# Rearranging the seam between a recurrent block and cross-attention: two weight splits, four filler products, a mean by chunks

### What is the reference?

```
x = x1 + sigmoid(xr2 @ Wfr.T) * (relu(xk2 @ Wfk.T)**2 @ Wfv.T)     # end of the recurrent block
for i in (1, 2):                                                   # 16 heads of width 128
    h = layer_norm(x) * scale_i + offset_i
    q, k, v = h @ wq_i + bq_i, ctx @ wk_i + bk_i, ctx @ wv_i + bv_i
    w = softmax over 128 keys and one bias key of q k^T / sqrt(128)
    x = x + (w v) @ wo_i + bo_i
x = x + gelu(layer_norm(x) @ w_fc1 + b) @ w_fc2 + b
```

### What does the change do?

1. *Recurrent block, PE.* The four filler products and the wait for all of `x2_ready` go. `x2_ready` is handed to the attention part, and the mean of turn 0 waits for it chunk by chunk.
2. *Turn 0.* Two halves (k20.0, k20.1) are made ahead of the mean. Behind the mean stand v20.0 and v20.1 instead of k20's halves; behind the variance k21, v21 and both halves of k22 instead of v20, k21, v21. DVE evicts the values of turn 0 instead of ACT. ACT evicts k21 ahead of the four `h_hi`, and k22 behind them, ahead of the table load for the exponential.
3. *Heads 0 to 15.* They make 14 halves instead of 16: heads 3, 9, 11 and 14 lose theirs, heads 10 and 12 gain one each.
4. *Order of units.* Through 2 and 3 k11 becomes unit 2, qo0 unit 3, v11 unit 4, qo1 unit 5; k12 and v12 are split in heads 3 and 5 (before: 4 and 6), so heads 3 and 5 split two units and heads 4 and 6 one. Some ring slots change.
5. *Turn 1, PE.* Both halves of k26 stand ahead (before: one), and v26.0 alone behind the context of head 15.
6. *Turns 1 and 2, ACT.* The high splits of head 15 (two units) and of head 31 (one unit) move from the end of the head to the turn, between `prob_out` and `context_high` of the last head. DVE's order stays as it is.

```diff
-MADE_IN_TURNS = ((0, 0, 0, 2, 6), (1, 2, 1, 2, 5), (0,) * 5)
-MADE_IN_HEADS = ((1, 2, 2, 1, 1, 1, 1, 1, 1, 1, 0, 1, 0, 1, 1, 1), (1, 2, 1, 0, 1, 1, 1, 1, 0, 0, 1, 0, 0, 0, 2, 2))
+MADE_IN_TURNS = ((2, 0, 0, 2, 6), (2, 1, 1, 2, 5), (0,) * 5)
+MADE_IN_HEADS = ((1, 2, 2, 0, 1, 1, 1, 1, 1, 0, 1, 0, 1, 1, 0, 1), (1, 2, 1, 0, 1, 1, 1, 1, 0, 0, 1, 0, 0, 0, 2, 2))
...
         pe.wait_ge(fr_gate, C)
-        for _ in range(4):
-            nc.tensor.matmul(s.K_B, ones_e, ctx[:, 0, :], start=True, stop=True)
-        pe.wait_ge(x2_ready, C)
...
                 prob_out(n * H - 1)
+                s.split_high(act, "head", n * H - 1)
                 context_high(n * H - 1)
...
-            for u in values_soon(behind_var):
+            for u in values_soon(behind_var) if n else ():
                 s.early_value_out(act, u)
-            if n:
-                keys_out(behind_var)
+            keys = heads_done("k", behind_var)
+            for u in keys if n else keys[:1]:
+                s.key_out(act, u)
             for c in range(C):
-                if c == 2 and n == 0:
-                    keys_out(behind_var)
                 act.wait_ge(scaled, n * C + c + 1)
                 nc.scalar.activation(h[0][:, c, 0:T], cen[:, c, :], ACT.Identity, bias=vec[:, n, 1, c:c + 1]).then_inc(h_hi, 1)
+            if n == 0:
+                for u in keys[1:]:
+                    s.key_out(act, u)
             s.prepare_table(act, ACT.Exp)
...
-            s.split_high(act, "head", g)
+            if g % H < H - 1:
+                s.split_high(act, "head", g)
...
-            for u in heads_done("v", behind_var)[len(values_soon(behind_var)):]:
+            for u in heads_done("v", behind_var)[len(values_soon(behind_var)) if n else 0:]:
                 s.value_out(dve, u)
...
                 if n:
                     pe.wait_ge(x_ready, (n - 1) * C + c + 1)
+                else:
+                    pe.wait_ge(x2_ready, c + 1)
                 mm = nc.tensor.matmul(MEAN_B, ones_e, x[:, c, :], start=c == 0, stop=c == C - 1)
```

More of the change, by code:

```diff
@@ L1155, in tensor, with attention_programs @@
         pe.wait_ge(fr_gate, C)
-        for _ in range(4):
-            nc.tensor.matmul(s.K_B, ones_e, ctx[:, 0, :], start=True, stop=True)
-        pe.wait_ge(x2_ready, C)
-    return bundle("Programs", sync=sync, gpsimd=gpsimd, scalar=scalar, vector=vector, tensor=tensor)
-def attention_programs(nc, s, psum, sb, sem, out):
+    return bundle("Programs", sync=sync, gpsimd=gpsimd, scalar=scalar, vector=vector, tensor=tensor, x2_ready=x2_ready)
+def attention_programs(nc, s, psum, sb, sem, x2_ready, out):
     T = N
@@ L1609, in xattn_kernel @@
         with ExitStack() as stack:
-            att = attention_programs(nc, s, psum, maker(stack, "a_", again), lambda n: sem("a_" + n), out)
+            att = attention_programs(nc, s, psum, maker(stack, "a_", again), lambda n: sem("a_" + n), rec.x2_ready, out)
             if sum(kept) > sum(again):
```

### What did one profiled run look like?

One profiled execution on the slowest core, in us unless ns is written; L12 is line 12 of the kernel. 1 busy time (PEld: TensorE's weight loads), 2 busy tenths in 40 slices (PEclk: granted clock), 3 DMA queues, 4 the chain that ended last, 5 costly groups with the idle time before them and its releaser, 6 DMA issues.

```text
span 426.9 us, 7305 instructions; the slowest of 8 cores (420.3 to 426.9 us)
## 1 busy us (share of the span) xinstructions
PE 408.0 (96%) x2722; PEld 360.1 (84%) x2722; DVE 294.9 (69%) x581; ACT 216.3 (51%) x526; POOL 27.6 (6%) x30
## 2 busy tenths in 40 slices
PE   5999999999997999999999999998999999999996
PEld 4867887766665578888899999987899999989996
DVE  1745279999997547726577776766687787589742
ACT  1515143221232334623767766755777877579631
POOL 0000025323321000000000000000000000000000
PEclk9999999999999899999999999999999999999999
DMA  7999686777758111211226335542143434714401
GB/s 195 330 330 321 210 189 175 203 215 215 213 162 247 53 51 49 98 52 53 96 99 175 121 101 163 173 160 100 49 150 106 143 123 130 239 55 154 142 2 49
DMA packets 20945, 62.87 MB, mean 147 GB/s; under 512 B 2352, under 2 KB 3504, under 8 KB 20912
## 3 DMA queue, kind: packets, MB, share of 16 engines
q1 hardware_dynamic: 20272, 61.91, 46.9%
q10 hardware_dynamic: 640, 0.51, 0.6%
HBM read 61.36 MB, written 1.05 MB: 146 GB/s over the span
## 4 chain that ended last, share of the span: by engine, by line
PE 71%; DVE 13%; DMA 9%; ACT 4%; issue 3%; DVEq 0%; ACTq 0%
PE psum L1498 15%; PE psum L1447 14%; PE psum L959 11%; DMA r_v_rep<-v_home 7%; PE psum L1464 3%; PE psum L441 3%; PE psum L1483 3%; PE psum L410 3%; PE psum L426 3%; PE psum L457 2%; PE psum L968 2%; DVE r_inflow L820 2%; DMA const<-in_const 2%; DVE r_m L830 2%; PE psum L1029 2%
## 5 line engine op out<-in xcount | busy, mean ns | idle before, releaser
L338 DVE TENSOR_TENSOR w_lo<-raw,w_hi 128x1024 fp32r<-128x1024 f32 x60 | 72.6, 1220 | 6.9 <-ACT w_hi L332 3.6
L332 ACT ACTIVATE w_hi<-raw 128x1024 fp32r<-128x1024 f32 x60 | 62.2, 1055 | 0.0
L1447 PE MATMUL psum<-a_h_hi,w_hi 128*128 128x256 f32 (+1 forms) x192 | 57.6, 300 | 2.2 <-DVE a_h_lo L342 1.1
L1498 PE MATMUL psum<-a_c_hi,w_hi 128*128 128x256 f32 x192 | 54.5, 284 | 1.0 <-DVE a_c_lo L342 0.8
L1447 PE MATMUL psum<-a_h_hi,w_lo 128*128 128x256 f32 (+1 forms) x192 | 54.2, 282 | 0.0
L1447 PE MATMUL psum<-a_h_lo,w_hi 128*128 128x256 f32 (+1 forms) x192 | 54.2, 282 | 0.0
L1498 PE MATMUL psum<-a_c_lo,w_hi 128*128 128x256 f32 x192 | 54.1, 282 | 0.0
L1498 PE MATMUL psum<-a_c_hi,w_lo 128*128 128x256 f32 x192 | 53.8, 280 | 0.0
L441 PE MATMUL psum<-r_ctx,whole 128*128 128x256 f32 x160 | 42.4, 396 | 0.0
L1447 PEld LDWEIGHTS psum<-a_h_hi,w_hi 128*128 128x128 f32 x192 | 36.4, 189 | 3.9 <-issue 1.6
L457 PE MATMUL psum<-raw,r_ctx 128*128 128x256 f32 x160 | 39.5, 383 | 0.0
(11 more groups left out here) (181 smaller groups left out, 835.5 us busy)
## 6 DMA issues: line engine op xcount, KB each, us to landing
raw<-in_weights SPq DMA_DIRECT2D x78, 512.0 KB, 4.0
whole<-in_weights SPq DMA_DIRECT2D x18, 512.0 KB, 12.9
r_v_rep<-v_home SPq DMA_DIRECT2D x32, 256.0 KB
x<-in_x SPq DMA_DIRECT2D x1, 512.0 KB, 7.2
r_ctx<-in_ctx SPq DMA_DIRECT2D x1, 512.0 KB, 8.6
v_home<-r_gate SPq DMA_DIRECT2D x4, 128.0 KB
out<-x SPq DMA_DIRECT2D x2, 256.0 KB, 2.1
r_mix<-in_mix SPq DMA_DIRECT2D x1, 320.0 KB, 10.5
```

The source lines that it names most:

```text
L332: nc.scalar.activation(w_high[slot][:, :], raw[slot][:, :], ACT.Copy).then_inc(w_hi, 1)
L338: nc.vector.tensor_tensor(w_low[slot][:, :], raw[slot][:, :], w_high[slot][:, :].bitcast(F32), ALU.subtract).then_inc(w_lo, 1)
L1447: mm = nc.tensor.matmul(dst, wp[a][:, off + c * P:off + c * P + P], src[b][:, c, 0:width], start=c == 0 and i == 0, stop=c == C - 1 and i ...
L1498: mm = nc.tensor.matmul(out_bank(c), wp[a][:, PIECE + c * P:PIECE + c * P + P], src[b][:, :], start=first and c % 2 == 0 and i == 0, stop= ...
```

### How long did it take before?

| | us |
|---|---|
| median of 3 runs | 430.27 (430.04 to 430.77) |
| the profiled execution's own time | 428.64 |
| its span on the slowest core (core 4) | 426.9 |
| spans of the 8 cores | 420.3 to 426.9 |
| PE busy in the span | 408.0 (96%) |
| DVE busy | 294.9 (69%) |
| ACT busy | 216.3 (51%) |

### What did the forecast say?

PE, busy 96% of the span, was taken as the bound. Terms −1.40 − 0.17 + 0.24 + 0.15 = −1.18 took the profiled 428.64 to 427.5 and the median from 430.27 to 429.1 us; range over all 428.2 to 430.7.

### Did it help?

Run time stayed within half a per cent, down by 0.35%.

| | before | after |
|---|---|---|
| median of 21 runs each, side by side | 430.77 us | 429.25 us |
| ratio after / before | | 0.9965 (95% interval 0.9949 to 0.9980) |
| the profiled execution's own time | 428.64 us | 429.46 us |
| its span, core 4 | 426.9 us | 427.7 us |

The changed kernel is faster by 0.35%, 1.5 us (0.9 to 2.2 by the interval). Three of the 42 runs, one before and two after, took 446 us and more (in those two, two cores of one die had a mean granted clock of 0.93), and all ratios here leave such runs out.

A forecast was written before the change was run, and what follows sets the result against it.

The forecast's parts named there:

- Turn 0, −0.17: End of recurrent block and turn 0: centering 0.54 earlier, mostly given back by k22's eviction; query 0 evicted 0.17 us earlier.
- Heads, −1.40: Heads 0 to 15: two halves fewer on PE at 0.70 us each, with at most 0.1 of stall at head 3.
- Turn 1, +0.24: Turn 1: waits at head 14 vanish, but two low splits ahead of c_lo(15) start output 15 0.24 us later.
- Turn 2, +0.15: Turn 2: one unit's split behind prob_out delays c_lo(31), so output 31 starts 0.15 us later.
- At nothing: Removed fillers, the whole wait for x2_ready, order of units 2 to 5 and ring slots: no cost or gain.
- A: Rival, 12%: ACT or DVE sets the heads without a half, 0 instead of −1.40, giving 430.5 us.
- B: Rival, 10%: PE's clock falls behind turn 1's gathered wait, at output 15; costs 1.7, giving 430.8 us.
- C: Rival, 20%: turn 1 gives −0.6 instead of +0.24, or turn 0 its whole 0.54; 428.3 us as the middle.

The follow-up runs named there:

- e4: The changed kernel, with the mean of turn 0 waiting for all four chunks of x at once; one run, 426.98 us.
- n2: The changed kernel, with the eviction of k22 moved from ahead of the table load to behind query 0's eviction; one run, 425.83 us.
- n3: The changed kernel, with DVE's low split of unit 5 moved behind the centering of turn 0; one run, 426.06 us.
- n5: The changed kernel, with head 2's key (k23) evicted behind query 3 instead of ahead of head 2's split; one run, 428.91 us.
- e1: The changed kernel without part 6 (splits of the last heads back at the end of the head); 427.98 us, ratio 0.9982 to the kernel before.
- n1: The changed kernel, with head 15's first high split ahead of prob_out, its second behind, and head 31's ahead; one run, 424.41 us.
- e3: The changed kernel without parts 5 and 6, so parts 1 to 4 alone; ratio 1.0006 to the kernel before.
- e2: The kernel before with part 6 alone (high splits of heads 15 and 31 behind the turn's prob_out); one run, 430.28 us.
- n4: The changed kernel with the edits of n1, n2 and n3 together; 426.28 us, ratio 0.9924 to the kernel before.
- n6: The changed kernel with the edits of n1, n2, n3 and n5 together; ratio 0.9918 to the kernel before.

### Why the prediction came out as it did

The forecast was 429.1; the median is 429.25. That these two are so close is partly luck: the kernel before came out at 430.77 (21 runs), 0.5 above the 430.27 (3 runs) that the forecast started from, and the medians fell by 1.52 and not by 1.17. The test of the mechanism is *w*: the sum was −1.18, and w gives −1.15. But its terms were not all right:

- *Turn 0, −0.17: measured −0.20.* Each link is in the timeline: centering −0.55 (forecast −0.54) with DVE late and not the mean, then the key's 0.36. The mean itself starts 0.49 ahead of the last addition to `x`, where 0.60 was forecast, since k20's 12 products took 1.53 and not 1.42; nothing waited for it. e4, n2 and n3 take out one link each and find it at its size.
- *Heads, −1.40: measured −1.24.* This is the term that was mis-sized. Heads 9, 11 and 14 do last 3.96 to 3.98. Head 3 was named as the exception, with "at most 0.1 of stall"; it stalls 0.20. The reserve was judged and not summed: 0.48 of key and 1.07 of split on ACT are ahead of the query's eviction, and PE has 0.71 less to do. n5 shows it: without the key ahead, 3.96. Two smaller things were left out of the term. The first half of head 22's value, with its bias product, is now made in head 0 and so ahead of score 0, which takes about 0.12 out of b (from score 0 to score 15 PE loads weights for halves 81 times instead of 94: 12 fewer for the two halves, 1 for the bias); and head 2 has a wait of 0.11 ahead of its score, which puts 0.06 back in. That is why b is −1.47 and not −1.40 once head 3 no longer waits.
- *Turn 1, +0.24: measured +0.15.* The mechanism is as forecast: the two low splits directly ahead of `c_lo(15)`, 282.61 − 279.25 = 3.36 from the first high split to it (forecast 3.37), a wait of 1.78 (forecast 1.8), none ahead of output 14. What was too much is the 0.07 by which the second half of k26 was to push the transposes. It was taken as 0.71 − 0.64, the half less the idle time of the earlier trace rows. But that idle time counts from the end of the last weight load, 0.19 long, while the next one could have started 0.12 behind its start; so the room was 0.64 + 0.19 − 0.12 = 0.71 and the half fills it exactly. The context of head 14 starts 2.31 behind the score of head 15, before 2.30. The rest of the miss, 0.02, is within what distances repeat.
- *Turn 2, +0.15: measured +0.13*, with 0.14 lost at output 31 as forecast, though not shown as an idle time; e1 and n1, which don't split there behind `prob_out`, are back at 6.93 and 6.92.
- *At nothing*: no high split waits for its load, so the order of units and the ring slots cost nothing, as said.

The misses of heads and turn 1 have opposite signs and nearly cancel: +0.16, −0.09.

*Rivals.* A, that the halves don't count, is refuted by head 9 at 3.98. B, a clock that falls behind the gathered wait, did not come at its place: the granted clock is 1.00 through the wait of 1.78, and none of the 16 falls of turn 1 in other profiles (last section) begins near it. Its price was put at 1.7; where the clock did fall, w grew by 1.1 to 1.2. C named two gains that were to be had, and they are there (n1 −1.27, n2 and n3 together −0.75), but not through this change: it leaves DVE's order and puts both splits on one side of `prob_out`. Parts 1 to 4 bring −1.44 (e3's w, 232.80, against 234.24); parts 5 and 6 take 0.29 of it back (233.09). The prediction also took it that a change here counts alike on the slowest core. The distances bear that out for cores whose clock keeps; e3's timed runs show that the slowest core of a run need not be such a core.

### What carries over to other kernels?

A block of work moved on an in-order engine from ahead of one consumer to ahead of the next moved the wait here and did not remove it (1.85 in e1, 1.78 in the changed kernel): look for an idle stretch of that engine which holds one piece of it (here 1.17 for a split of 1.05), and split the block around the operation that ends the stretch. Count the room for a filler from start to start, not from the idle time, which begins where the last weight load ends. And where the start of a kernel varies by more than the change is worth, compare distances from a point behind it on undisturbed cores, compare the fastest cores of the timed runs, and use timed medians for the verdict only.

### What did the runs show of the hardware?

I had not expected that single cores lose TensorE's clock for a short time, at a place that has nothing to do with the wait in question. By busy time in stretches of 2 us, core 3 of e1 (columns of the earlier trace rows):

```profile
292.00:294.00 2.00, 1.26 (x11) 1.09 (x9) 1.19 (x4) 1.33 (x4) 0.00 (x0) 1.00 0.62 223
294.00:296.00 2.00, 1.68 (x10) 1.07 (x9) 1.58 (x4) 1.70 (x3) 0.00 (x0) 0.98 0.00 0
296.00:298.00 2.00, 2.00 (x10) 2.00 (x11) 0.00 (x0) 1.22 (x3) 0.00 (x0) 0.50 0.00 0
298.00:300.00 2.00, 2.00 (x14) 2.00 (x13) 0.92 (x3) 0.43 (x3) 0.00 (x0) 0.66 0.00 0
```

and what PE did before it fell, by the timeline: query 16 waiting for the chunks of `h`.

```profile
293.62 0.19 PEld L1446 LDWEIGHTS psum<-a_h_hi,w_hi 128*128 128x128 f32 x1 [0.91 <-issue]
294.36 0.19 PEld L1446 LDWEIGHTS psum<-a_h_hi,w_hi 128*128 128x128 f32 x1 [0.31 <-DVE a_h_lo L342]
295.14 0.19 PEld L1446 LDWEIGHTS psum<-a_h_hi,w_hi 128*128 128x128 f32 x1 [0.37 <-DVE a_h_lo L342]
295.81 0.20 PEld L1446 LDWEIGHTS psum<-a_h_hi,w_hi 128*128 128x128 f32 x1 [0.25 <-DVE a_h_lo L342]
```

The granted clock goes from 1.00 to 0.50 (2.4 to 1.2 GHz) behind four waits of under 1 us each, 1.84 in all, between which PE works. It stays there for 3.4 us, and w grows by 1.1 to 1.2: e1 234.15 against 233.03, e2 235.62 against 234.46, e3 233.96 against 232.80. In all 16 such falls the fall begins 12.3 to 12.7 behind the start of the mean of turn 1, which is behind these waits. The same waits stand in every kernel, and most cores pass them at full clock: of 8 cores none falls here before, none after, 2 in e1, 3 in e2, 1 in e3, 1 in e4, 0 in n1, 4 in n2, 0 in n3, 1 in n4, 2 in n5, 2 in n6. That goes with no edit that I can name: n2 and n3, with 4 and 0, differ from the changed kernel in turn 0 only. What decides on which core it falls stays open, as does whether shorter waits for `h_lo` would prevent it; neither was tried.

The Trainium skill, "TensorE: Matmul & The Clock Gate", section "Part 1: The HAM clock gate (the "warmup" mystery)", says that the default state is throttled and that activity releases the throttle. These traces agree in so far as every such fall stands behind waits. The longest single wait of the turn is not where it happens: the 1.78 stands in five of the profiled kernels on all 8 cores, and the clock is kept there each time.
